# Splitting the last routing group and re-cutting the stores of the parked keys in a two-layer transformer kernel

### Which function is being tuned?

```python
x = x + L0_xattn(layernorm(x), ctx)   # cross attention, self attention, FFN (256 -> 1024 -> 256), each with an output norm
x = x + L0_ffn(layernorm(x))          # router over 8 experts (the eighth is empty), top 2, 7 expert FFNs, 256 slots each
x = x + L1_xattn(layernorm(x), ctx)   # cross attention over the same ctx, other weights
x = x + L1_ffn(layernorm(x))          # half of the tokens by router score go through one more FFN
```

```python
weights = softmax(x @ router_w.T + router_b)
topk_vals, topk_idx = top_k(weights, 2)
# place in the queue of the expert: a running count over the tokens, in order; valid where count <= cap (256)
```

### What does the change do?

It has two independent parts.

**Routing groups.** The last of four groups, blocks 6 and 7, becomes two groups of one block each. The group of block 6 gets its own planned times; the group of block 7 stands where the old group stood.

**Stores of the parked keys.** `park_store` still issues two DMAs of 256 KB per block, but cuts the block by part (high, low) instead of by half of the partitions. The source of one DMA is now one part of all 128 partitions; its destination `k_park[b, :, c]` has the extents 2, 64, 512, where it was 64, 2, 512.

```diff
--- before.py
+++ after.py
@@ -360,13 +360,13 @@
 
         def route_at(g, step):
 
-            late = (3, 3, 6, 0)[g]
-            return group_start(g) + (0, 1.6, 2.4, 4.4, 6.2 + late, 7 + late, 9.2 + late)[step]
-
-        GROUPS = [(0, 2), (2, 4), (4, 6), (6, 8)]
+            late = (3, 3, 6, 0, 0)[g]
+            return group_start(g) + ((0, 1.2, 2.9, 3.4, 6.6, 7.4, 14.5) if g == len(GROUPS) - 2 else (0, 1.6, 2.4, 4.4, 6.2 + late, 7 + late, 9.2 + late))[step]
+
+        GROUPS = [(0, 2), (2, 4), (4, 6), (6, 7), (7, 8)]
 
         def group_start(g):
-            return ffn_start(GROUPS[g][1] - 1) + 37.2 + slack(GROUPS[g][1] - 1)
+            return ffn_start(B - 1) + 30 if g == len(GROUPS) - 2 else ffn_start(GROUPS[g][1] - 1) + 37.2 + slack(GROUPS[g][1] - 1)
 
         def tiles_of(g):
             return TB * GROUPS[g][0], TB * GROUPS[g][1]
@@ -471,8 +471,8 @@
                     n = NA + b
                     yield park_at(b, "store") if b < 6 else T_E0 - 3.2 + 0.1 * b
                     sp.wait_ge(sm["k_split"], n + 1)
-                    for s in range(2):
-                        sp.dma_start(k_park[b, s].rearrange("c p x -> p c x"), park_k(b)[64 * s:64 * s + 64].rearrange("p c t x -> p c (t x)").bitcast(F32)).then_inc(sm[f"park{b % 4}"], 16)
+                    for c in range(2):
+                        sp.dma_start(k_park[b, :, c], park_k(b)[:, c].bitcast(F32)).then_inc(sm[f"park{b % 4}"], 16)
                     sp.wait_ge(sm["park_s"], b + 1)
                     sp.dma_start(v_park[b], PARK_V[b % 4]).then_inc(sm[f"park{b % 4}"], 16)
```

### What does the profiler show before the change?

How to read it: one execution, slowest core, us unless ns; L and a number is a source line. 1 busy time by engine, 2 the same in 40 slices (tenths; PEclk the granted TensorE clock), 3 DMA queues, 4 the chain that set the end, 5 groups by cost and what they waited for, 6 DMA issues and landing times.

```text
span 919.1 us, 16982 instructions
## 1 busy us (share of the span) xinstructions
PE 778.9 (85%) x6620; PEld 634.1 (69%) x6620; DVE 559.3 (61%) x1142; ACT 435.0 (47%) x727; POOL 384.1 (42%) x372
## 2 busy tenths in 40 slices
PE   4768999999999778999998599992547888779897
PEld 4656777777777547999898488882434566548896
DVE  4467888888888644898873011112657698765432
ACT  3146767777777566563634112120115466564232
POOL 7565563533564454747443230004554355242200
PEclk9979999999999999999998799996658799999999
DMA  7966776558764601201075576552463575500011
GB/s 185 178 121 104 129 120 102 84 113 135 111 101 93 82 1 48 79 15 42 17 266 145 188 249 228 163 103 63 82 109 73 87 120 93 83 2 1 24 36 35
DMA packets 60548, 92.15 MB, mean 100 GB/s; under 512 B 8978, under 2 KB 35601, under 8 KB 59652
## 3 DMA queue, kind: packets, MB, share of 16 engines
q1 hardware_dynamic: 56498, 83.68, 43.7%
q0 software_dynamic: 3072, 6.04, 2.9%
q10 hardware_dynamic: 898, 1.34, 0.9%
HBM read 45.13 MB, written 16.40 MB: 67 GB/s over the span
## 4 chain that ended last, share of the span: by engine, by line
PE 65%; DVE 14%; DMA 7%; POOL 4%; issue 4%; ACT 3%; SPq 2%; another core or an unknown queue 0%; POOLq 0%; DVEq 0%; ACTq 0%
PE ps L701 8%; PE ps L195 7%; DVE nmax L1459 7%; PE ps L766 7%; PE ps L197 6%; PE ps L196 6%; PE ps L861 6%; PE ps L875 5%; PE ps L723 4%; PE ps L219 3%; PE ps L914 3%; PE ps L924 3%; PE ps L740 2%; ACT prob L1048 1%; SPq L484 1%
## 5 line engine op out<-in xcount | busy, mean ns | idle before, releaser
L1459 DVE TENSOR_REDUCE nmax<-ps 128x4 f32<-128x1024 f32 x192 | 234.7, 1225 | 98.7 <-PE ps L701 94.9
L1048 ACT ACTIVATE prob<-ps 128x1024 f32<-128x1024 f32 x192 | 196.5, 1023 | 82.2 <-PE ps L723 80.2
L1233 POOL TENSOR_TENSOR rstd<-var,half 128x2 f32<-128x2 f32 x56 | 44.1, 787 | 280.9 <-DVE var L1398 206.5
L701 PE MATMUL ps<-kst,qst 50*128 50x256 f32 (+1 forms) x768 | 101.7, 346 | 46.1 <-DVE nmax L1459 33.3
L701 PEld LDWEIGHTS ps<-kst,qst 50*128 50x128 f32 (+1 forms) x768 | 61.6, 198 | 88.2 <-DVE nmax L1459 45.9
L766 PE MATMUL ps<-prob,vext 128*32 128x256 f32 x1536 | 105.6, 393 | 0.6 <-ACT oext L1061 0.6
L723 PE MATMUL ps<-qst,kst 51*128 51x256 f32 (+1 forms) x768 | 83.0, 295 | 21.0 <-DMA qst<-m_hi 11.1
L723 PEld LDWEIGHTS ps<-qst,kst 51*128 51x128 f32 (+1 forms) x768 | 62.1, 195 | 27.4 <-DMA qst<-m_hi 13.4
L1604 DVE COPY vext<-ps 128x512 f32<-128x512 f32 x7 | 4.8, 692 | 106.1 <-PE ps L875 56.2
L766 PEld LDWEIGHTS ps<-prob,vext 128*32 128x32 f32 x1536 | 41.0, 111 | 31.9 <-issue 3.8
L1061 ACT ACTIVATE oext<-ps 128x256 f32<-128x256 f32 x96 | 37.0, 386 | 42.2 <-PE ps L740 25.3
(11 more groups left out here) (299 smaller groups left out, 2051.6 us busy)
## 6 DMA issues: line engine op xcount, KB each, us to landing
qst<-q_parts SPq DMA_DIRECT2D x138, 128.0 KB, 3.9
kst<-k_parts SPq DMA_DIRECT2D x93, 128.0 KB, 5.3
e_in<-in_ein SPq DMA_DIRECT2D x5, 1024.0 KB, 5.1
e_out<-in_eout SPq DMA_DIRECT2D x5, 1024.0 KB, 8.2
k_park<-kpart SPq DMA_DIRECT2D x16, 256.0 KB
kst<-k_park SPq DMA_DIRECT2D x16, 256.0 KB, 5.9
ctx_raw<-in_ctxT SPq DMA_DIRECT2D x8, 256.0 KB, 6.4
v_park<-vext SPq DMA_DIRECT2D x8, 256.0 KB
```

Source lines behind the costliest of these rows:

```text
L701: last = pe.matmul(score_pair(n, p)[:, 512 * s + S * t:512 * s + S * (t + 1)], qst[j][a:b, p, t * P:(t + 1) * P], kst[j][a:b, p, :], start ...
L1048: act.activation(probs[p % 4][:].rearrange("p i t s -> p (i t s)"), T_PS, ACT.Exp).then_inc(sm["exp_done"], 1)
L1459: dve.tensor_reduce(nmax[n % 2][:, :, :, p].rearrange("p t s -> p s t"), score_pair(n, p).rearrange("p (s t k) -> p s t k", s=2, t=TB), AX ...
```

### What were the times without the change?

| what | value |
|---|---|
| runs (us) | 918.22, 920.81, 928.3; median 920.81 |
| the profiled execution | 920.81 us |
| its span, first to last instruction | 919.1 us |
| mean granted TensorE clock | 0.936 |
| TensorE matmul busy | 778.9 us (85% of the span) |
| VectorE, ScalarE, GpSimd busy | 559.3, 435.0, 384.1 us |

### What was expected?

TensorE was most of the chain that ended last, with DMA 7% and GpSimd 4%. Expert 1's +49.7, +1.8 for its first half and half a microsecond of queue waits made +52 on 920.81: 973 us, range 950 to 1003.

### What happened to the run time?

Run time went up by 4.2%.

The changed kernel is slower: 961.20 us in the median of four runs (959.49 to 963.42) against 922.05 (918.22 to 928.30) for the kernel before on the same chip, a ratio of 1.042 (95% interval 1.036 to 1.048). The profiled execution took 964.49 us, with a span of 962.8 and a mean granted clock of 0.909. Against the profiled execution of before (920.81) that is +43.7 us, where the prediction had +52.

What follows compares the result with a forecast made beforehand.

Steps and rivals of the forecast that it cites:

- The mechanism of the stores: Parked-key stores: outermost extent 2 puts each on one fixed pair of engines in queue order, delaying expert 1 by 49.7 us.
- The price of a store: Each parked-key store puts 131,072 bytes on each of two engines at 22.5 GB/s, taking 5.8 us.
- Expert 0's tokens: Token load on SP's queue: issued at about 528 after block 7's `park_lo`, landing at about 552.
- landing after 20 us and more: Sign in the profile after: expert 0's tokens land 20 us and more after being issued at about 528.
- The cold clock: Expert 1's first half on TensorE: slowed after idling from 570 to 584, as expert 0's was before, +1.8 us.
- the waits of a later queue: Added to the delay of expert 1: waits of a later queue cost half a microsecond.
- The routing groups: Last scatter before expert 0: tokens could be issued 5.1 us earlier, but the gain is hidden whole behind `park_lo` at 528.
- rival 1: Parked-key stores stay on all engines, nobody waits for them, and -5.1 us is left: 915.7 us; chance 0.06.
- Rival 4: Weights and tokens pass the stores on the pair; only waits on `park0` to `park3` hold: about 960 us; chance 0.04.
- the likeliest case: Parked-key stores queue on one pair at 5.0 to 7.4 us each: 960 to 999 us; chance 0.79.
- rival 2: Each parked-key store takes two engines, but another pair each time: 916 to 921 us; chance 0.06.
- rival 3: Parked-key stores on one slower pair, 12.7 GB/s per engine, 10.3 us each: 1045 us; chance 0.05.

Runs made afterwards that it cites:

- kernel of stores by themselves: Separate kernel computing nothing of the reference: 256 KB stores with destination outermost extents 2 to 128; 7.8 and 7.7 us at extent 2, 2.0 at 128.

### Why was the prediction right, and where not?

**The mechanism of the stores** held: two engines for each, one fixed pair, in the queue's order, evictions released by a DMA at an even pace, a gap ahead of expert 0 and another ahead of expert 1, the scatters' end hidden. The row that decided was that of another transfer, L552, which has only its extent in common with the stores: the prediction calls the stores "just L552's form", but L552 has 16 partitions at the source and not 128. That the queue keeps its order it read from the earlier trace rows as the second and third load of tokens; that row is a minimum, median and maximum, and the second load landed after 8.7 us, the third after 11.8. The conclusion held all the same.

**The price of a store** is the term that was mis-sized: 5.8 us predicted, 5.1 measured, 25.5 GB/s for an engine instead of 22.5. The 22.5 came from half a microsecond of one store on sixteen engines, which was a low sample: in the kernel of stores by themselves sixteen engines reach 24. The pair runs near the upper end that the prediction had kept from the weight loads (26 GB/s). Sixteen stores make that 16 x 0.7 = 11.2 us of the 11.9 by which expert 1 came earlier than forecast (+37.8 for +49.7). The tokens of expert 0, behind twelve stores, landed at 543.7 and not at 552, and 12 x 0.7 is 8.4.

**Expert 0's tokens** were to be issued at 528 and were at 533.91. The walk had let SP issue freely and only the data queue up; in fact SP's queue stalls with them. So the sign "landing after 20 us and more" didn't come either: they landed 9.8 us after the issue. The end was not later for it, since the pair was busy all the same, and the landing is what counts.

**The cold clock** was to cost expert 1 1.8 us and cost 3.05 in the first half (10.22 for 7.17) and 0.7 in the transposes (1.13 for 0.45). With these, 37.8 + 3.05 + 0.7 = 41.5 is the shift of the last expert's copy. "From expert 1 on nothing differs" holds within the scatter of that stretch, and 2.3 us of the +43.7 come from it. The clock's term was too small because it was taken from expert 0, whose first half ran at 0.50 for some 3.7 us; expert 1's ran so for some 6.2. So in round numbers +43.7 instead of +52 is made of 11.9 us too much up to expert 1's start, 0.5 for the waits of a later queue that no row shows, 2.0 too little for the clock, and these 2.3.

**The routing groups** were hidden whole, as forecast: the stores alone are no better than both parts (1.048 and 1.042). As rival 1 priced them, -5.1 and 915.7 us if the stores cost nothing, they hold in the traces and not in the timed runs.

**Rival 4** gave about 960 us (973 less its 8 is 965; where the other 5 come from it doesn't say), nearest to the median of 961.2, and yet it isn't what happens: the evictions come one by one at the pair's pace, and the wide store behind a narrow one needed 7.8 us. The time alone could not have told it from the likeliest case with a store at 5.1. Rivals 1 and 3 fell with the share of 0.13 and the 25.5 GB/s for an engine, rival 2 with the 13.1 us of two together. For rival 3 the prediction gave a pace of 23 us; its own price of 10.3 makes it 21 to 22, and 11 was measured.

### What carries over to other kernels?

Before a DMA is cut another way, write down the outermost extent of source and destination of each: that number, not the bytes or the count of DMAs, set here how many engines work (2, 4, 8, sixteen, with the destination's extent varied and 128 at the source), and the narrow form took 5.1 us for 256 KB where sixteen engines did the old cut in some 1.4 (262,144 bytes at 193 GB/s). A narrow transfer is not paid where it stands but by what is issued behind it on the same queue, so follow the queue down to the first load that somebody waits for. And a gain of half a per cent whose step every trace shows can all but vanish in the timed runs, so time it in many of them, with the unchanged kernel beside it as a control.

### What was not expected of the hardware?

- SP's queue stalls at the issue: some 5 us for an instruction that takes 0.6 otherwise, in two of the three issues of a block once narrow stores are queued ahead, and 4.44 us in the kernel before behind 4 MB of weights.
- Two engines alone reach 25.5 GB/s each on stores, sixteen together 24 in the stores by themselves (393 GB/s at 1.03) and 21 to 22.5 in windows of the whole kernel (338 GB/s at a share of 1.00 or 0.94), and sixteen with sources of only 64 partitions 12.7 to 13.9 (193 GB/s at 0.95, 215 at 0.97).
- A store alone costs more than its bytes: one of extent 2 took 7.8 us from its issue to the return behind the wait, but two together 13.1, so the second added 5.3 only. About 1 us passes before the first byte moves, and the first 2.5 to 3 us run at some 28 GB/s instead of 50.
- TensorE's first half of an expert after idleness took 10.22 us, where it took 8.98 and 8.88 for expert 0 of the kernels before and after, and 7.17 at a granted clock of 1.00. The 10.22 began with some 6.2 us at 0.50, the 8.98 with 3.7 and the 8.88 with 3.5.
